# Stage change of a two-layer graph-attention kernel in a new order

## The chip, the cores and the metric

The kernel runs on the 8 cores of one Trainium2 chip. Each core works on 16 of the 128 graphs, in 4 groups of 4, and the cores exchange nothing. The time is in device microseconds (us) of the slowest core. PE stands for TensorE's matmuls, DVE for VectorE, ACT for ScalarE, POOL for GpSimd and SP for SyncE, which only issues transfers here.

## The reference, cut to what matters

`x` is (128 graphs, 128 nodes, 384), `adj` is (128, 128, 128) of zeros and ones. Two residual blocks follow each other:

```
h = relu(layernorm(x));  x = x + L0(h, adj)
h = relu(layernorm(x));  x = x + L1(h, adj)
```

`L0` runs two layers of its own (A and B below). Each takes scores `h (h W_left^T)^T` above and on the diagonal and `h (h W_right^T)^T` below it, divides by sqrt(384), takes the exponential, masks with `adj`, divides by the row's sum, multiplies with `h W_lin^T + b`, and ends in a layer norm (unbiased deviation plus 1e-3, scale `a`, shift `b`) and a relu. `L1` takes scores `h h^T / sqrt(384)`, a softmax, masks with `adj`, divides by the row's sum, multiplies the part above the diagonal with `h W_left + b_left`, the part below with `h W_right + b_right`, the diagonal with `h W_self + b_self`, and ends in a layer norm and a relu.

## The kernel before, in words

**Precision.** A matrix is split into a high half (a cast by ACT) and a low half (value minus high half, by DVE or POOL), both of a type that PE multiplies fast. Each product is three matmuls: high by high, high by low, low by high. So nearly every PE result passes ACT, then DVE or POOL, before PE can use it again.

**First stage** (`l0_phase`). The groups of layers A and B are interleaved. PE's order is written out by hand in `order`, lines 169 to 187: `turn` (12 transposes of 128x128 that lay h on its side), `project` (the score projections, 6 banks, `pt_hi` and `pt_lo`), `values`, `scores`, `context`. ACT, DVE and POOL have lists of their own in the same sense (lines 524 to 608, 747 to 885, 964 to 1009); each engine works its list strictly in order, and semaphores join them. DVE's `centre` (line 630) subtracts a mean and scales, with one instruction per graph; `pt_low` (653) frees a projection's bank; `turned_low` (641, 645) gives the low half of a transposed block; `values_out` (666), `residual` (716) and `last_scores`, `last_mask_exp`, `last_e_low` (732 to 744) serve the last group by halves. Projections use three PSUM banks in a ring, so the fourth waits for the first's `pt_low`, and scores wait for the last three.

**Between the stages** all engines pass the end of one block and the start of the next. What stage two needs of stage one lies in `kept` buffers. Stage one leaves group 2 of layer B (`before_c`) without its affine step and group 3 (`tail_c`) without its normalisation. Stage two does both in gaps of its first groups.

**Second stage** (`l1_phase`, groups t = 0 to 3). Per group PE does scores (line 1267), the left values of graph 0, the turning of the cross scores (1279), the other values, the transposes of the next group (1312) and the context. Before the next scores, DVE has to finish the low halves `ht_lo` (1590). In group 0 ACT normalises `before_c` (1365), POOL multiplies it by `a` (1749), makes the masks (1824), then adds `b` (1756). The last group adds its biases by a matmul with a row of ones and the rows `bias_rows`, high half in row 0 and low half in row 32 (1286); these rows were prepared in stage one (588, 861).

The adjacency of stage two's group 0 and the x of its group 1 are loaded by SP at its start (1194, 1196); h of group 0 was laid on its side at the end of stage one.

## Time and profile before

| | us |
|---|---|
| median of 3 runs | 349.18 (349.02 to 349.3) |
| the profiled execution | 349.06 |
| span of its slowest core (3), first to last instruction | 347.3 |
| spans of the 8 cores | 345.7 to 347.3 |
| busy in the span: PE, DVE, POOL, ACT | 331.1, 265.4, 206.5, 172.1 |

The span is of one execution under the profiler, on its slowest core; 1.8 us of the execution lie around it. A row of the timeline gives start, length, engine, line, operation, output and inputs; a bracket gives the engine's idle time before it and what ended it. A matmul's shown length overlaps that of the next one.

### The profile page before, as it was taken

To read this page: it belongs to the slowest core of one execution; us is meant where nothing else is said; L and a number is where in the kernel's file an instruction comes from. 1 tells how busy PE (TensorE), PEld (TensorE's weight loads), DVE (VectorE), ACT (ScalarE), POOL (GpSimd) and SP (SyncE) were. 2 spreads that over 40 slices of the span, in tenths; PEclk is the share of its full clock that TensorE was granted. 3 is DMA by queue.
4 is the path that set the end of the run, shared out by engine and by line. 5 is a ranking of instruction groups with operands and counts; after the bars stand their busy time and mean duration, and the time that the engine had idled before them with its cause. 6 is when DMAs were issued, how large, how long until landed. Compare 5 with 4: busy or idle time off the path is not lost. (4 is left out here: it accounts for less than half of the span.)

```text
span 347.3 us, 5303 instructions; the slowest of 8 cores (345.7 to 347.3 us)
## 1 busy us (share of the span) xinstructions
PE 331.1 (95%) x1905; PEld 306.7 (88%) x1905; DVE 265.4 (76%) x567; ACT 172.1 (50%) x341; POOL 206.5 (59%) x249
## 2 busy tenths in 40 slices
PE   7999999999999999999999999979999999999990
PEld 7889879989989989989988878969989999999990
DVE  5776696747565768765868867957999889999796
ACT  1533662635439335529461779277523822846330
POOL 3114454512750893835678352639968999998961
PEclk9999999999999999999999999999999999999996
DMA  7894090020390000047200353022066010152222
GB/s 165 237 213 128 15 281 11 0 60 3 89 160 19 1 0 2 2 147 245 70 1 0 86 172 122 2 90 63 1 184 211 0 32 0 48 145 82 92 91 91
DMA packets 27337, 29.18 MB, mean 84 GB/s; under 512 B 1328, under 2 KB 27056, under 8 KB 27312
## 3 DMA queue, kind: packets, MB, share of 16 engines
q1 hardware_dynamic: 27168, 28.65, 29.0%
q8 instruction: 15, 0.25, 0.3%
q10 hardware_dynamic: 144, 0.20, 0.2%
q14 instruction: 10, 0.08, 0.1%
HBM read 23.34 MB, written 5.51 MB: 83 GB/s over the span
## 5 line engine op out<-in xcount | busy, mean ns | idle before, releaser
L932 POOL TENSOR_TENSOR val_lo<-val,val_hi 128x384 fp32r<-128x384 f32 x31 | 30.2, 982 | 41.1 <-ACT val_hi L471 40.5
L653 DVE TENSOR_TENSOR pt_lo<-pp,pt_hi 128x512 fp32r<-128x512 f32 x48 | 32.4, 683 | 27.4 <-ACT pt_hi L464 27.4
L464 ACT CAST pt_hi<-pp 128x512 fp32r<-128x512 f32 x48 | 27.9, 587 | 46.1 <-PE pp L362 46.1
L1255 PE MATMUL l_pq<-kept_w_hi,ht_split 128*128 128x384 f32 x144 | 48.9, 340 | 0.1
L1256 PE MATMUL l_pq<-kept_w_lo,ht_split 128*128 128x384 f32 x144 | 48.4, 336 | 0.0
L1257 PE MATMUL l_pq<-kept_w_hi,ht_split 128*128 128x384 f32 x144 | 48.4, 336 | 0.0
L471 ACT CAST val_hi<-val 128x384 fp32r<-128x384 f32 x32 | 16.1, 514 | 32.7 <-DVE val L666 32.5
L1255 PEld LDWEIGHTS l_pq<-kept_w_hi,ht_split 128*128 128x128 f32 x144 | 27.1, 188 | 0.5 <-DVE l_val L1491 0.5
L1256 PEld LDWEIGHTS l_pq<-kept_w_lo,ht_split 128*128 128x128 f32 x144 | 27.1, 188 | 0.0
L1257 PEld LDWEIGHTS l_pq<-kept_w_hi,ht_split 128*128 128x128 f32 x144 | 27.1, 188 | 0.0
L1817 POOL TENSOR_TENSOR l_val_lo<-l_val,l_val_hi 128x384 fp32r<-128x384 f32 x24 | 23.7, 1014 | 1.1 <-ACT l_val_hi L1340 1.1
L940 POOL TENSOR_TENSOR eu<-um 128x512 f32<-128x512 f32 x7 | 9.0, 1292 | 24.7 <-DVE um L678 24.7
L905 POOL TENSOR_TENSOR m_right<-adj_n,after 128x512 f32<-128x512 f32 x8 | 10.8, 1345 | 21.5 <-DMA adj_n<-in_adj 21.4
L360 PE MATMUL pp<-ht_hi_a,kept_w_hi 128*128 128x512 f32 x54 | 21.4, 397 | 0.8 <-DVE pt_lo L653 0.8
L362 PE MATMUL pp<-ht_hi_a,kept_w_lo 128*128 128x512 f32 x54 | 21.3, 394 | 0.0
L361 PE MATMUL pp<-ht_lo_a,kept_w_hi 128*128 128x512 f32 x54 | 21.3, 394 | 0.0
L666 DVE TENSOR_TENSOR val<-pq,bias 128x384 f32<-128x384 f32 x32 | 16.8, 549 | 5.8 <-PE pq L362 5.7
L361 PE MATMUL pp<-ht_split,w_hi 128*128 128x512 f32 x54 | 21.1, 390 | 0.0
L362 PE MATMUL pp<-ht_split,w_lo 128*128 128x512 f32 x54 | 21.1, 390 | 0.0
L360 PE MATMUL pp<-ht_split,w_hi 128*128 128x512 f32 x54 | 21.0, 389 | 0.0
L510 ACT ACTIVATE c<-c,rsum 128x384 f32<-128x384 f32 x28 | 15.0, 616 | 5.4 <-DVE rsum L693 5.4
L618 DVE BATCH_NORM_STATS2 stats<-c 128x6 f32<-128x384 f32 x28 | 14.1, 553 | 2.7 <-ACT c L510 2.7
(248 smaller groups left out, 1068.0 us busy)
## 6 DMA issues: line engine op xcount, KB each, us to landing
xres<-in_x SPq DMA_DIRECT2D x4, 768.0 KB, 5.9
xin<-x_scratch SPq DMA_DIRECT2D x4, 768.0 KB, 6.3
xin<-in_x SPq DMA_DIRECT2D x3, 768.0 KB, 8.6
x_scratch<-xres SPq DMA_DIRECT2D x3, 768.0 KB, 3.6
adj_tr<-in_adj_t SPq DMA_DIRECT2D x8, 256.0 KB, 5.8
adj_n<-in_adj SPq DMA_DIRECT2D x8, 256.0 KB, 6.8
l_xres<-x_scratch SPq DMA_DIRECT2D x2, 768.0 KB, 7.5
out<-l_xres SPq DMA_DIRECT2D x2, 768.0 KB, 4.4
```

Source lines behind the costliest of these rows:

```text
L360: pe.matmul(out, l_hi, r_hi, start=(n == 0), stop=False)
L361: pe.matmul(out, l_hi, r_lo, start=False, stop=False)
L362: mm = pe.matmul(out, l_lo, r_hi, start=False, stop=(n == last))
L464: act.copy(pt_hi[:, m, w, :], bank[:]).then_inc(pt_hi_ready[s], 1)
L471: act.copy(val_hi[:, i, 0:H], val[:, i, :]).then_inc(val_hi_ready[s], 1)
L653: dve.tensor_tensor(pt_lo[:, m, w, :], bank[:], pt_hi[:, m, w, :].bitcast(F32), ALU.subtract).then_inc(empty, 1)
L666: dve.tensor_tensor(val[:, i, :], bank[:, 0:H], bias[:, s, :], ALU.add).then_inc(empty, 1)
L932: pool.tensor_tensor(val_lo[:, i, 0:H], val[:, i, :], val_hi[:, i, 0:H].bitcast(F32), ALU.subtract).then_inc(val_lo_ready[s], 1)
L1255: pe.matmul(out_ap, l_hi, r_hi, start=(first and n == 0), stop=False)
L1256: pe.matmul(out_ap, l_hi, r_lo, start=False, stop=False)
L1257: mm = pe.matmul(out_ap, l_lo, r_hi, start=False, stop=(n == last))
L1817: pool.tensor_tensor(val_lo[w][:, i, 0:H], val[w][:, i, :], val_hi[w][:, i, 0:H].bitcast(F32), ALU.subtract).then_inc(val_lo_ready, 1)
```

## The change

Nothing of what is computed changes. The lists of all engines do:

- **PE**: in the last round the scores of group 3, set B, come ahead of the transposes for stage two's group 0.
- **ACT**: the last group's exponentials and casts come ahead of `turned`, which is spread between them. The split of the last weight moves into the projection. The bias rows are cast for all 128 partitions in one instruction, after the first value of the last group. At the start of stage two, ACT's affine step on `before_c` is gone, and the division of `tail_c` comes after the first value's cast.
- **DVE**: in round t = 3, `centre` of c comes ahead of `centre` of xin, which goes behind the value copies; `e_low` comes ahead of `residual`. The bias subtraction moves to stage two, group 1. In the last group, scores and edges of both halves come ahead of `turned_low`. In stage two's group 0 it does `before_c`'s affine step in eight instructions, six ahead of the first value and two behind the sums of the scores. `ones` is zero apart from rows 0 and 32.
- **POOL**: the first value's low half comes ahead of the inverse deviations. Stage two starts with the masks, and its affine work on `before_c` is gone.
- **SP**: the last adjacency load of stage one goes out between a store and the wait for it. Stage two's first two loads (adjacency of group 0, x of group 1) go out in stage one, into kept buffers.

The diff, cut (semaphore and buffer declarations left out):

```diff
@@ -88,7 +88,7 @@
         adj_n = [sb(f"adj_n{s}", [P, G, S]) for s in (A, B)]
-        adj_tr = [sb(f"adj_tr{s}", [P, G, S]) for s in (A, B)]
+        adj_tr = [kept["adj_tr"], sb("adj_tr_b", [P, G, S])]
         m_left = [sb(f"m_left{s}", [P, G, S]) for s in (A, B)]
@@ -183,7 +183,7 @@
         order += [("project", B, LAST, HALVES[0]), ("context", B, LAST - 1, ()), ("project", B, LAST, HALVES[1]),
-                  ("values", B, LAST, (0,)), ("turn", A, groups, ()), ("scores", B, LAST, ()),
+                  ("values", B, LAST, (0,)), ("scores", B, LAST, ()), ("turn", A, groups, ()),
                   ("values", B, LAST, (1, 2, 3)), ("context", B, LAST, ())]
@@ -309,6 +309,10 @@
                     sp.dma_start(x2_g[t - 2], xres[:]).then_inc(x2_stored, 16)
+                    if t == LAST:
+                        sp.wait_ge(e_ready[B], LAST)
+                        load_adj(B, LAST)
                     sp.wait_ge(x2_stored, 16 * (t - 1))
@@ -316,8 +320,11 @@
                 sp.dma_start(xres[:], x_g[t - 1]).then_inc(xres_loaded, 16)
-            sp.wait_ge(e_ready[B], LAST)
-            load_adj(B, LAST)
+            sp.wait_ge(e_ready[A], groups)
+            sp.dma_start(kept["adj_tr"][:], adj_t_g[0]).then_inc(kept["adj_ready"], 16)
+            wait_turned(A, groups)
+            sp.dma_start(xin[:], x2_g[1]).then_inc(kept["x_ready"], 16)
             sp.wait_ge(l1_consts_loaded, 16 * (len(l1_consts) + 1))
@@ -581,29 +588,28 @@
                     e_high(B, t - 1)
-                    act.wait_ge(l1_consts_loaded, 16 * (len(l1_consts) + 1))
-                    act.wait_ge(rows_step, 1)
-                    for row in (slice(0, 1), slice(LOW_ROW, LOW_ROW + 1)):
-                        high = act.copy(kept["bias_rows"][row], kept["l1_consts"][0][row])
-                    high.then_inc(rows_high, 1)
             for j in ALL:
...
                     context_out(B, LAST - 1)
+                    weights_high(8)
                 elif j == KC:
                     context_scale(B, LAST - 1)
-            weights_high(8)
             val_high(B, LAST, (0,))
-            turned(A, groups)
+            act.wait_ge(l1_consts_loaded, 16 * (len(l1_consts) + 1))
+            act.copy(kept["bias_rows"][:], kept["l1_consts"][0][:])
             last_exponential(0)
+            last_exponential(1)
             last_e_high(0)
+            turned(A, groups, (0,))
+            last_e_high(1)
             val_high(B, LAST, (1,))
-            last_exponential(1)
+            turned(A, groups, (1,))
             val_high(B, LAST, (2,))
-            last_e_high(1)
+            turned(A, groups, (2,))
             val_high(B, LAST, (3,))
@@ -749,8 +755,10 @@
             dve.memset(val_lo[:, :, H:HV].bitcast(F32), 0.0).then_inc(consts_set, 1)
-            dve.memset(kept["ones"][:].bitcast(F32), 1.0)
-            dve.memset(kept["bias_rows"][:].bitcast(F32), 0.0).then_inc(rows_step, 1)
+            dve.memset(kept["ones"][:].bitcast(F32), 0.0).then_inc(rows_step, 1)
+            dve.wait_ge(rows_step, 1)
+            for row in (0, LOW_ROW):
+                dve.memset(kept["ones"][row:row + 1].bitcast(F32), 1.0)
             dve.wait_ge(consts_set, 1)
@@ -844,43 +852,37 @@
                     pt_low(B, t - 1, ALL[KC:])
-                    centre(2, t + 1, xin, z_ready[A])
                     centre(A, t, c[A], z_ready[B])
...
                     values_out(B, t - 1, (1, 2, 3))
+                    centre(2, t + 1, xin, z_ready[A])
+                    e_low(B, t - 1)
                     residual(t - 2)
-                    e_low(B, t - 1)
                 if 2 <= t < LAST:
                     residual(t - 2)
-            def bias_rows():
-                low = slice(LOW_ROW, LOW_ROW + 1)
-                dve.wait_ge(rows_high, 1)
-                dve.tensor_tensor(kept["bias_rows"][low], kept["l1_consts"][0][low], kept["bias_rows"][low].bitcast(F32), ALU.subtract)
-            bias_rows()
             for j in ALL:
...
                     inverse_sums(B, LAST - 1)
+                elif j == KC:
+                    weights_low(8)
             values_out(B, LAST, (0,))
             moments(B, LAST - 1, c[B], c_scaled[B])
-            weights_low(8)
             last_scores(0)
-            turned_low(A, groups, (0,))
+            last_scores(1)
             last_mask_exp(0)
-            turned_low(A, groups, (1,))
+            last_mask_exp(1)
             last_e_low(0)
             values_out(B, LAST, (1,))
-            last_scores(1)
+            last_e_low(1)
+            turned_low(A, groups, (0,))
             values_out(B, LAST, (2,))
-            last_mask_exp(1)
+            turned_low(A, groups, (1,))
             values_out(B, LAST, (3,))
-            last_e_low(1)
             last_values_low()
@@ -1005,8 +1007,9 @@
             masks(B, LAST)
+            values_low(B, LAST, (0,))
             sigma_inverse(B, LAST - 1)
-            values_low(B, LAST, (0, 1, 2))
+            values_low(B, LAST, (1, 2))
 def l1_phase(nc, kept, x, x2, adj_t, out):
@@ -1187,20 +1192,17 @@
             def iteration(t):
-                if t < groups - 2:
-                    if t >= 1:
-                        wait_front(sp, t - 1)
+                if 1 <= t < groups - 2:
+                    wait_front(sp, t - 1)
                     sp.dma_start(xin[:], x_g[t + 1]).then_inc(x_loaded, 16)
-                if t == 0:
-                    sp.dma_start(adj_tr[:], adj_t_g[0]).then_inc(adj_loaded, 16)
                 if t < groups - 1:
...
                 if t == 0:
-                    sp.wait_ge(before_step, 6)
+                    sp.wait_ge(before_step, 2 * G + 1)
                     sp.dma_start(x_g[groups - 2], tail_x[:]).then_inc(x2_stored, 16)
@@ -1283,6 +1285,7 @@
                 if t == groups - 1:
+                    pe.wait_ge(bias_split, 1)
                     pe.matmul(bank[:, 0:H], kept["ones"][:], kept["bias_rows"][:, w, :], start=True, stop=False)
@@ -1358,13 +1361,6 @@
                 table = jobs(t)
-                if t == 0:
-                    act.wait_ge(before_step, 2)
-                    for i in range(G):
-                        z = act.activation(before_c[:, i, 0:H], before_c[:, i, 0:H], ACT.Identity,
-                                           scale=before_inv[:, 3, i:i + 1], bias=before_inv[:, 2, i:i + 1])
-                    z.then_inc(before_step, 1)
                 crosses(table)
@@ -1372,14 +1368,15 @@
                 ex.then_inc(e_ready, 1)
-                if t == 0:
-                    act.wait_ge(tail_rsum_step, 2)
-                    for i in range(G):
-                        divided = act.activation(tail_c[:, i, 0:H], tail_c[:, i, 0:H], ACT.Copy, scale=tail_rsum[:, 1, i:i + 1])
-                    divided.then_inc(tail_divided, 1)
                 highs = [job[1:] for job in value_order(t) if job[0] == "val" and job[1] != SELF]
                 for n_done, (w, i) in enumerate(highs):
+                    if t == 0 and n_done == 1:
+                        act.wait_ge(tail_rsum_step, 2)
+                        for graph in range(G):
+                            divided = act.activation(tail_c[:, graph, 0:H], tail_c[:, graph, 0:H], ACT.Copy,
+                                                     scale=tail_rsum[:, 1, graph:graph + 1])
+                        divided.then_inc(tail_divided, 1)
                     if n_done == 1:
@@ -1513,6 +1510,18 @@
             dve.reciprocal(tail_rsum[:, 1, :], tail_rsum[:, 0, :]).then_inc(tail_rsum_step, 1)
+            def before_centre():
+                for i in range(G):
+                    dve.scalar_tensor_tensor(before_c[:, i, 0:H], before_c[:, i, 0:H], before_mv[:, i, 0:1], a1[:], ALU.subtract,
+                                             ALU.mult).then_inc(before_step, 1)
+            def before_scale(graphs):
+                dve.wait_ge(before_step, G)
+                for i in graphs:
+                    dve.scalar_tensor_tensor(before_c[:, i, 0:H], before_c[:, i, 0:H], before_inv[:, 3, i:i + 1], b1[:], ALU.mult,
+                                             ALU.add).then_inc(before_step, 1)
             def sum_scores(t, table):
@@ -1554,8 +1563,13 @@
                     moments(END, t - 1, c[(t - 1) % 2])
+                else:
+                    before_centre()
+                    before_scale((0, 1))
                 value_out(LEFT, 0, table)
                 sum_scores(t, table)
+                if t == 0:
+                    before_scale((2, 3))
                 for i in range(1, G):
@@ -1572,12 +1586,16 @@
                 context_low(t)
+                if t == 1:
+                    low_row = slice(LOW_ROW, LOW_ROW + 1)
+                    dve.tensor_tensor(kept["bias_rows"][low_row], bias[low_row], kept["bias_rows"][low_row].bitcast(F32),
+                                      ALU.subtract).then_inc(bias_split, 1)
                 if t == 0:
...
                     moments(TAIL, 0, tail_c)
-                    dve.wait_ge(before_step, 5)
+                    dve.wait_ge(before_step, 2 * G)
                     dve.scalar_tensor_tensor(tail_x[:], before_c[:, :, 0:H], 0.0, tail_x[:], ALU.max, ALU.add).then_inc(before_step, 1)
@@ -1736,26 +1754,6 @@
         def _(pool):
-            def before_bias():
-                pool.tensor_tensor(before_inv[:, 1, :], before_inv[:, 3, :], before_mv[:, :, 0], ALU.mult).then_inc(before_step, 1)
-                pool.wait_ge(before_step, 1)
-                pool.tensor_tensor(before_inv[:, 2, :], before_inv[:, 1, :], num[:, RECIP, :], ALU.mult).then_inc(before_step, 1)
-            def before_times_a():
-                pool.wait_ge(before_step, 3)
-                for i in range(G):
-                    done = pool.tensor_tensor(before_c[:, i, 0:H], before_c[:, i, 0:H], a1[:], ALU.mult)
-                done.then_inc(before_step, 1)
-            def before_plus_b():
-                pool.wait_ge(before_step, 4)
-                for i in range(G):
-                    done = pool.tensor_tensor(before_c[:, i, 0:H], before_c[:, i, 0:H], b1[:], ALU.add)
-                done.then_inc(before_step, 1)
             def inverse(n, step0):
@@ -1896,12 +1894,8 @@
                 last_inverse(3)
-            before_bias()
-            before_times_a()
             pool.wait_ge(consts_set, 1)
             masks(0)
-            before_plus_b()
             for t in range(groups - 1):
```

## Rows read from the trace of the kernel before

**Rows 1.** The page, section 1: busy time, share of the span, instructions.

```profile
PE 331.1 (95%) x1905; PEld 306.7 (88%) x1905; DVE 265.4 (76%) x567; ACT 172.1 (50%) x341; POOL 206.5 (59%) x249
```

**Rows 2.** The timeline of PE, 190 to 231 us: start, length, what, [idle before <-releaser].

```profile
190.83 0.28 PE L362 MATMUL pq<-pt_hi,ht_split 128*128 128x256 f32 x1
191.75 1.53 PE L351 MATMUL pp<-ident,c 128*128 128x128 f32 x12 [0.64 <-DVE c L630]
...
207.21 0.50 PE L360 MATMUL pp<-ht_hi_a,w_hi 128*128 128x512 f32 x1 [0.80 <-DVE pt_lo L653]
...
215.17 1.47 PE L351 MATMUL pp<-ident,xin 128*128 128x128 f32 x12
...
227.88 0.44 PE L360 MATMUL pq<-val_hi,eu_hi 128*128 128x386 f32 x1 [1.17 <-DVE eu_lo L744]
...
230.04 1.67 PE L1267 MATMUL l_pp<-ht_split 128*128 128x256 f32 x12 [0.83 <-PEq L64]
```

**Rows 3.** The timeline of PE in the second stage.

```profile
232.77 0.34 PE L1256 MATMUL l_pq<-kept_w_lo,ht_split 128*128 128x384 f32 x1
232.94 0.34 PE L1257 MATMUL l_pq<-kept_w_hi,ht_split 128*128 128x384 f32 x1
233.35 0.70 PE L1279 MATMUL l_pp<-ident,l_u_cross 128*128 128x128 f32 x4
...
251.43 1.53 PE L1312 MATMUL l_pp<-ident,xin 128*128 128x128 f32 x12 [0.20 <-ACT xin L1346]
...
258.02 1.66 PE L1267 MATMUL l_pp<-ht_split 128*128 128x256 f32 x12 [0.61 <-DVE ht_split L1590]
```

**Rows 4.** The timeline of DVE ahead of the transposes at 191.75.

```profile
186.29 3.85 DVE L630 TENSOR_SCALAR xin<-xin,mv_in,inv_in 128x384 f32<-128x384 f32 x4
```

**Rows 5.** The timeline of DVE around the last projection.

```profile
198.77 2.26 DVE L716 SCALAR_TENSOR_TENSOR xres<-c,xres 128x1536 f32<-128x1536 f32 x1
202.87 0.83 DVE L683 TENSOR_TENSOR eu_lo<-eu,eu_hi 128x512 fp32r<-128x512 f32 x1 [1.84 <-ACT eu_hi L481]
205.10 1.35 DVE L861 TENSOR_TENSOR bias_rows<-l_bias,bias_rows 1x1152 fp32r<-1x1152 f32 x1 [1.40 <-ACT bias_rows L588]
206.46 0.69 DVE L653 TENSOR_TENSOR pt_lo<-pp,pt_hi 128x512 fp32r<-128x512 f32 x1
```

**Rows 6.** The timeline of POOL: masks of the first layer's last group.

```profile
212.09 1.29 POOL L905 TENSOR_TENSOR m_right<-adj_n,after 128x512 f32<-128x512 f32 x1 [7.66 <-DMA adj_n<-in_adj]
```

**Rows 7.** The timeline of DVE at the end of the first layer.

```profile
226.84 0.99 DVE L744 TENSOR_TENSOR eu_lo<-eu,eu_hi 128x256 fp32r<-128x256 f32 x1
227.75 0.55 DVE L722 TENSOR_TENSOR val_lo<-val,val_hi 128x384 fp32r<-128x384 f32 x1
```

**Rows 8.** The timeline of ACT at the start of the second stage.

```profile
230.53 2.51 ACT L1365 ACTIVATE c<-c,inv_b 128x384 f32<-128x384 f32 x4 [0.81 <-POOL inv_b L1743]
```

**Rows 9.** The timeline of POOL at the start of the second stage.

```profile
236.70 1.22 POOL L1824 TENSOR_SCALAR_AFFINE_SELECT l_m_lr<-l_adj_tr 128x512 f32<-128x512 f32 x2
237.89 2.29 POOL L1756 TENSOR_TENSOR c<-c,b 128x384 f32<-128x384 f32 x2
```

**Rows 10.** The timeline of POOL and DVE late in the second stage.

```profile
334.42 1.01 POOL L1860 TENSOR_TENSOR l_zc<-l_zc,l_gamma 128x384 f32<-128x384 f32 x1
...
334.42 1.43 DVE L1644 SCALAR_TENSOR_TENSOR l_c<-l_c,l_mv,l_gamma 128x384 f32<-128x384 f32 x1
...
342.42 0.61 DVE L1644 SCALAR_TENSOR_TENSOR l_c<-l_c,l_mv,l_gamma 128x384 f32<-128x384 f32 x1
```

**Rows 11.** The timeline of DVE in the second stage's group 0.

```profile
233.32 0.56 DVE L1491 TENSOR_TENSOR l_val<-l_pq,l_bias 128x384 f32<-128x384 f32 x1 [2.70 <-PE l_pq L1257]
...
238.02 1.43 DVE L1531 TENSOR_TENSOR l_et<-l_e,l_m_lr 128x512 f32<-128x512 f32 x1 [1.81 <-POOL l_m_lr L1824]
```

**Rows 12.** The timeline of DVE in the second stage's group 1.

```profile
275.77 0.56 DVE L1491 TENSOR_TENSOR l_own<-l_pq,l_bias 128x384 f32<-128x384 f32 x1 [0.96 <-PE l_pq L1257]
...
279.96 1.29 DVE L1590 SCALAR_TENSOR_TENSOR ht_split<-l_pp,ht_split 128x512 fp32r<-128x512 f32 x2 [0.33 <-ACT ht_split L1395]
```

More of the change, by code:

```diff
@@ L134, in l0_phase @@
         l1_consts_loaded = sem("l1_consts_loaded")
-        rows_high, rows_step = sem("rows_high"), sem("rows_step")
+        rows_step = sem("rows_step")
         x_loaded, xres_loaded, x2_stored = sem("x_loaded"), sem("xres_loaded"), kept["x2_stored"]
@@ L443, in _, with turned @@
         def _(act):
-            def turned(s, g):
-                for k in range(KC):
+            def turned(s, g, chunks=range(KC)):
+                for k in chunks:
                     bank, full, empty, use = bank_of("ht", s, g, k)
@@ L1048, in l1_phase @@
         xres = sb("xres", [P, G, H])
-        adj_tr = sb("adj_tr", [P, G, S])
+        adj_tr = kept["adj_tr"]
         m_lr = sb("m_lr", [P, 2, G, S])
@@ L1082, in l1_phase @@
         consts_set = sem("consts_set")
-        x_loaded, xres_loaded, adj_loaded, tail_loaded = sem("x_loaded"), sem("xres_loaded"), sem("adj_loaded"), sem("tail_loaded")
+        x_loaded, adj_loaded = kept["x_ready"], kept["adj_ready"]
+        xres_loaded, tail_loaded = sem("xres_loaded"), sem("tail_loaded")
         x2_stored, out_stored = kept["x2_stored"], kept["out_stored"]
@@ L1092, in l1_phase @@
         et_hi_ready, et_lo_ready = sem("et_hi_ready"), sem("et_lo_ready")
+        bias_split = sem("bias_split")
         val_hi_ready, val_lo_ready = sem("val_hi_ready"), sem("val_lo_ready")
@@ L1925, in build @@
             "inv": sb("inv_b", [P, 4, G]),
-            **{name: ctx.enter_context(nc.semaphore(name)) for name in ("x2_stored", "out_stored", "last_stored", "final_stored")},
+            **{name: ctx.enter_context(nc.semaphore(name)) for name in ("adj_ready", "x_ready", "x2_stored", "out_stored", "last_stored", "final_stored")},
             "bias_rows": sb("bias_rows", [P, 3, H], F32R),
@@ L1929, in build @@
             "adj_diag": sb("adj_diag", [P, x.shape[0]]),
+            "adj_tr": sb("adj_tr", [P, G, P]),
             "ident": sb("ident", [P, P]),
```

## The prediction

> **What bounds the kernel now.** I read the page first: TensorE (PE) is busy 331.1 of 347.3 us [rows 1], so almost nothing can be gained that is not one of its pauses. A change of order adds no matmul and removes none. I then listed PE's waits and read its timeline around each pause, from the last layer's end through the first group of the second stage [rows 2, 3]. The reader is to see, in each bracket, how long PE was idle and whose result ended it. Six places lie where the diff touches the code:
>
> - before the transposes of group 3, set B, 0.64 us for VectorE's (DVE's) centring;
> - in the last projection, 0.80 us for DVE's pt_lo;
> - in the last context, 1.17 us for DVE's eu_lo;
> - at the stage change, 0.83 us in which every engine goes through the block's end;
> - in stage two, 0.20 us before the first transposes, for ScalarE's (ACT's) xin, and 0.61 us before the next scores, for DVE's low halves;
> - without a bracket, the turning of the cross scores at 233.35: the matmul before it starts at 232.94 and such matmuls follow each other every 0.17 us (232.77 to 232.94), so it is 0.24 us late.
>
> A bracket understates the loss, because a matmul's shown length overlaps the next one: 0.34 us long, 0.17 us apart. So 0.17 us is added to a bracket after a 384-column matmul. After the scores I add 0.16 (0.28 long, and 0.11 to 0.12 apart by the same ratio, 256 columns to 384). The first instruction after a pause is also longer, 0.44 against 0.34 us, 0.10 more [rows 2, 3].
>
> **Part 1: centring of c ahead of xin in L0's last round.** DVE centres xin first, and that takes 3.85 us beside GpSimd (POOL) [rows 4]; the centring of c, for which PE waits, begins only at 190.1. Reversed, c's four instructions start at 186.3 and end by 190.14 even if they take xin's whole 3.85 us. PE's last score starts at 190.83, so the wait disappears: 0.80 us. The xin centring moves behind the value copies. Only the transposes at 215.17 use it [rows 2], more than 10 us later.
>
> **Part 2: bias rows out, residual behind e_low.** On DVE the bias subtraction waited 1.40 us for ACT's two one-row copies and ran 1.35; pt_lo followed at 206.46 to 207.15, and PE started at 207.21 [rows 2, 5]. Now both pieces are gone from there, but the residual of 2.26 us, which ran before eu_lo, stands between eu_lo and pt_lo. Everything ahead of it moves 0.8 us up with part 1: eu_lo starts at 202.87 - 0.8 = 202.1, takes 0.83, the residual 2.26 and pt_lo 0.69 [rows 5], which ends at 205.9. PE wants it at 207.21 - 0.97 - 0.8 = 205.4. So at the late end 0.4 us of the pause stays. At the early end nothing stays: eu_lo waits for a chain through GpSimd's masking, which until now ran beside the residual and now runs beside shorter instructions. I take the early end: 0.80 + 0.17 = 0.97 us gained, low end 0.6. The third weight's low half, a subtraction over as many columns as the bias rows (so 1.35 us), moves in before the fifth pt_lo, and the scores start only after the sixth. It ends within about 0.2 us of PE's need by this schedule. So 0 to 0.5 us is at risk, and I take 0.1.
>
> On the SP queue, the adjacency load of the last group now goes out beside the store of the residual instead of behind it and behind the xres load. Its masks began at 212.09, when the transfer had landed, and take 1.29 us and a second instruction [rows 6]. They are wanted for the first scores, about 216, so there are some 2 us to spare. Loading stage two's adjacency and x early costs SP two issues with nobody behind them.
>
> **Part 3: scores and edges before transposes.** The twelve transposes at 215.17, 1.47 us as shown, stand ahead of the scores [rows 2]. With scores first, the edge chain gets that time, and DVE no longer mixes turned_low into it. In the old order the second half's eu_lo ran at 226.84 to 227.83 [rows 7] and PE waited 1.17. In the new order the scores start at 215.17 - 1.7 = 213.5, take 36 x 0.12 = 4.3 us and end at 217.8. Masking, sum, exponential, edges, cast and subtraction, six steps of at most 1.0 us [rows 7], bring the last eu_lo to 222 or 223. PE needs it at 227.88 - 1.34 - 1.7 = 224.8, so that wait goes entirely. What is late next is the last value: copy, cast and val_lo, 0.55 us each by val_lo's row [rows 7] with the handing over, need about 1.8 us from the last product, and PE is there after three contexts of three matmuls, 1.5 us; so 0.1 to 0.3 us stays. Gain 1.17 + 0.17 - 0.2 = 1.14 us, low end 0.8. The 0.83 us at the stage change stays; its end is set by ACT's last copy of a context, which follows PE.
>
> **Part 4: the affine step on DVE, masks at once.** ACT spent 2.51 us at the start of stage two on c [rows 8]; without it, it copies the cross scores as they land, so the 0.24 us goes. The mask input is there at the start, so POOL's masks, at 236.70 before [rows 9], stand ready 1.3 us after the start. DVE gets eight two-tensor instructions over 128x384. The nearest rows are L1644: 0.61 us alone, 1.43 us where it starts together with a POOL multiplication [rows 10]. I take 0.61, since POOL does only 1.22 us of masks [rows 9] and then waits for casts: 4.9 us. What covers them is DVE's own idle time, 2.70 before the first value and 1.81 before the masking, 4.5 us; and the masking's two like instructions, the first of which took 1.43 us while POOL added b to c [rows 9, 11], should fall to about 0.7 each, 1.4 us less together, as that addition is gone from POOL. Net DVE is 1.0 us earlier at the point from which its chain ran to the late ht_lo. PE waited 0.61 + 0.17 there, so that goes, and with POOL freed of eight instructions the inverse and ACT's centring come earlier, so 0.20 + 0.17 goes too. Sum 0.24 + 0.37 + 0.78 = 1.39; DVE's lead shrinks to about 0.6 where it must wait for PE's right-hand values, so I take 1.3. Bounds: none gained, or all of it.
>
> Row against rule: rows 10 show this instruction at 0.61 or 1.43 us, and rows 11 the masking slowed in the same way. The Trainium skill (SBUF — State Buffer, "Who interferes with whom") says that a VectorE instruction with two SBUF inputs and a GpSimd one that reads SBUF exclude each other for the whole instruction. By that rule this part cannot be free while the masks run: up to both of them, 1.2 us, would be added, which uses up DVE's lead and would bring the sum down by 0.3 us or so.
>
> The bias subtraction lands in stage two's group 1, 1.35 us, behind et_lo. DVE waits 0.96 and 0.33 us there [rows 12], 1.29 together, so it costs nothing; without that cover it would cost 1.35. Its high half, now one cast by ACT over as many columns as a weight's, runs while ACT waits for the last scores' sums, and POOL's first low half goes ahead of inverses that only stage two uses: nothing for either. The start of the kernel loses a memset, in front of a wait for x: nothing.
>
> **Sum.** 0.80 + 0.97 - 0.10 + 1.14 + 1.30 = 4.11, and 0.10 each for four pauses that vanish, 0.4: 4.5 us. The profiled execution took 349.06 us (span 347.3), 0.12 below the median, so 349.18 - 4.5 = **344.7 us**.
>
> **Rivals.**
> 1. *DVE remains the bound in stage two's first group.* The diff gives the busiest helper there 4.9 us more. If the covers are not additive, ht_lo stays as late after the stage change as now: 1.4 us less gained, 346.1. For: DVE has to wait for PE's values anyway. Against: 4.5 us of idle just before. Chance 0.20.
> 2. *The last projection pays.* The residual and the split weights push pt_lo, the pause in it stays (0.97) and a new one before the scores opens (0.5): 346.2, and with the late last value of part 3 (0.34) 346.5. For: 0.2 us of slack. Against: it takes both late ends. Chance 0.10.
> 3. *The change doesn't do what it says*: the vanished pauses return as waits further on, say the same DVE-POOL-ACT chain that delays later transposes, 349.2. Against: that chain hangs on PE's own results, not on a fixed time. Chance 0.04.
> 4. *Slower:* all eight instructions at 1.43 us, 11.4 against 5.9 us of room (4.5 and 1.4): DVE 5.5 us late at ht_lo, PE with it, against 3.2 us gained in the first layer: 351.5. It turns slower from a mean of 1.14 us each ((5.9 + 3.2) / 8). For: rows 10 show such a price. Against: POOL would have to be busy throughout, and its own affine work has just been taken away. Chance 0.06.
>
> **How the numbers follow.** The forecast's chance is 0.60. Its bounds are 343.8, with the 0.4 us of leftovers that I charged gone and up to 0.5 of the stage change's 0.83 with them, and 345.5, with the low ends of parts 2 and 3 (0.37 and 0.34). The range 343.8 to 346.8 takes in rivals 1 and 2 and leaves about 0.15 out. 0.2% of this time is 0.7 us, about what a measurement tells from nothing. Faster by that: 0.60 + 0.20 + 0.10 = 0.90; within it 0.04; slower 0.06.
>
> **What would show it.** PE's timeline: no bracket before the c transposes; none in the last projection; scores before the xin transposes; at most 0.3 us in the last context; first cross turning directly behind the ninth matmul; none before the first transposes; under 0.2 before the scores of group 1. DVE's timeline: eight instructions near 0.6 us, masking at 0.7 each. Wrong would be: a bracket for masks or adjacency before the last scores are summed, ht_lo still behind PE, or a total outside the range with all these in place.

## The result and the profile after

The changed kernel takes **348.27 us** (median of 9 runs, 347.46 to 348.98) against 349.3 us (349.02 to 349.97, 9 runs) for the one before. The ratio is 0.9965, 95% interval 0.9956 to 0.9973: 1.2 us faster, where 4.5 were predicted. It lies outside the predicted range. The profiled execution took 347.46 us. Its slowest core, 4, spans 345.7 us; the eight spans are 343.4 to 345.7. In three executions (382.78 us of the kernel before, 371.24 of E1, 387.19 of E4) one die ran slower at a lower clock, and the ratios leave them out.

The page answers to [rows 1] with this line, and below it stands the first line of its chain that ended last:

```profile
PE 331.7 (96%) x1905; PEld 309.6 (90%) x1905; DVE 267.6 (77%) x576; ACT 169.0 (49%) x336; POOL 198.7 (57%) x239
...
DVE 10%; PE 10%; POOL 10%; issue 2%; ACT 1%; DVEq 0%; POOLq 0%
```

PE is as busy as before and POOL has 8 us less to do, yet POOL's share of the chain is 10%, where it was 3%. An engine with less work has moved onto the path. PE's timeline on core 4 shows the place:

```profile
189.98 1.47 PE L358 MATMUL pp<-ident,c 128*128 128x128 f32 x12
...
224.84 0.41 PE L367 MATMUL pq<-val_hi,eu_hi 128*128 128x386 f32 x1 [0.24 <-issue]
226.44 1.66 PE L1269 MATMUL l_pp<-ht_split 128*128 128x256 f32 x12 [0.83 <-PEq L64]
229.52 0.60 PE L1281 MATMUL l_pp<-ident,l_u_cross 128*128 128x128 f32 x4
247.12 1.47 PE L1315 MATMUL l_pp<-ident,xin 128*128 128x128 f32 x12
253.12 1.67 PE L1269 MATMUL l_pp<-ht_split 128*128 128x256 f32 x12 [0.30 <-DVE ht_split L1608]
...
302.50 2.22 PE L1315 MATMUL l_pp<-ident,xin 128*128 128x128 f32 x12 [2.19 <-ACT xin L1349]
...
309.70 1.48 PE L1269 MATMUL l_pp<-ht_split 128*128 128x256 f32 x11
```

The brackets of [rows 2, 3] that the change aimed at are gone or small. But ahead of group 2's transposes in stage two stands a pause of 2.19 us, where the kernel before has 0.28, and those transposes take 2.22 us where they took 1.53. Cutting core 4 at these instructions gives the account; each number is the difference of two start times, and the last column is the first experiment's kernel:

| stretch on core 4, us | before | after | E1 |
|---|---|---|---|
| start of the c transposes | 190.60 | 189.98 | 189.40 |
| to stage two's first scores | 38.29 | 36.46 | 36.47 |
| to group 1's scores | 28.75 | 26.68 | 26.66 |
| to group 2's transposes | 47.72 | 49.38 | 47.71 |
| to group 2's scores | 5.61 | 7.20 | 5.60 |
| to the wait for a late l_val_lo | 26.54 | 26.52 | 26.50 |

Up to group 1's scores 4.5 us are won: 0.6 ahead of the c transposes, 1.8 from there to stage two, and 2.1 in its group 0. Then 1.66 us are lost up to group 2's transposes, and 1.59 behind them. What is left is 1.3 us.

Two of these numbers hold more than the change of order. The 0.6 is small because cores 4 to 7 of this execution have a granted clock of 0.81 to 0.86 from 20 to 30 us, with no bracket of PE's there. Their c transposes start at 189.98 to 190.56, those of cores 0 to 3 at 188.78 to 189.97. The 2.1 has a part from the early load: on core 4 of the kernel before, POOL's masks waited for the adjacency of stage two's group 0.

```profile
236.31 1.22 POOL L1824 TENSOR_SCALAR_AFFINE_SELECT l_m_lr<-l_adj_tr 128x512 f32<-128x512 f32 x2 [0.70 <-DMA l_adj_tr<-in_adj_t]
```

Cores 2, 3 and 5 had no such wait, took 28.02, 27.98 and 27.99 us from stage two's first scores to group 1's instead of 28.75, and gain 1.3. Cores 0, 6 and 7 waited 0.30, 0.26 and 0.82 us and took 28.33, 28.31 and 28.83.

**The second loss is TensorE's clock.** Busy time by windows; the fourth value after the colon is the granted clock:

```profile
core 0: us, PE busy (x), PEclk, DMA share, GB/s
...
300.00:305.00 5.00, 3.28 (x23) 1.00 0.42 93
305.00:310.00 5.00, 5.00 (x35) 1.00 0.75 228
...
core 4: us, PE busy (x), PEclk, DMA share, GB/s
...
300.00:305.00 5.00, 2.81 (x16) 0.82 0.08 23
305.00:310.00 5.00, 5.00 (x27) 0.84 0.89 261
```

0.82 and 0.84 mean that part of these windows ran at 1.2 GHz, right behind a pause of 2.19 us. Core 0 has the same pause and kept 2.4 GHz. Cores 1 to 4 lost the clock and took 7.15 to 7.21 us from the transposes to the next scores; cores 0 and 5 to 7 took 5.60 or 5.61, like all cores before.

**The first loss comes through POOL.** Group 2's transposes wait for ACT's centring of xin, and that for a chain of four-column instructions on POOL. POOL on core 4:

```profile
268.70 0.81 POOL L1761 TENSOR_TENSOR l_inv<-l_inv,l_mv 128x4 f32<-128x4 f32 x1
269.58 1.31 POOL L1763 TENSOR_TENSOR l_inv<-l_inv,num 128x4 f32<-128x4 f32 x1
270.85 3.73 POOL L1815 TENSOR_TENSOR l_val_lo<-l_val,l_val_hi 128x384 fp32r<-128x384 f32 x4
...
275.83 3.65 POOL L1809 TENSOR_TENSOR c<-c,b 128x384 f32<-128x384 f32 x4
279.44 5.44 POOL L1176 TENSOR_TENSOR l_zc<-l_zc,l_gamma 128x384 f32<-128x384 f32 x4
284.96 3.94 POOL L1184 TENSOR_TENSOR l_zc<-l_zc,l_beta 128x384 f32<-128x384 f32 x4
...
295.58 1.72 POOL L1768 TENSOR_TENSOR l_inv<-l_mv,num 128x4 f32<-128x4 f32 x1
297.39 1.87 POOL L1759 TENSOR_TENSOR l_inv<-l_inv,num 128x4 f32<-128x4 f32 x1
299.33 0.30 POOL L1761 TENSOR_TENSOR l_inv<-l_inv,l_mv 128x4 f32<-128x4 f32 x1
299.71 0.20 POOL L1763 TENSOR_TENSOR l_inv<-l_inv,num 128x4 f32<-128x4 f32 x1
```

and DVE on the same core:

```profile
269.48 1.35 DVE L1591 TENSOR_TENSOR bias_rows<-l_bias,bias_rows 1x1152 fp32r<-1x1152 f32 x1
...
295.06 2.19 DVE L1560 SCALAR_TENSOR_TENSOR l_xres<-l_zc,l_xres 128x1536 f32<-128x1536 f32 x1
```

No row of POOL's in this stretch has a bracket: it has no idle time in which a delay could be made up. The instruction at 269.58 handles four columns. It took 0.20 us in the kernel before and takes 1.31 here; it ends at 270.89, when DVE's one-partition bias subtraction ends (270.83). Later the inverse for xin, for which ACT's centring at 299.95 waits, meets DVE's residual at 295.06. Its four rows take 4.28 us from 295.58 to the next instruction at 299.86; before, they took 3.73 (298.99 to 302.72). The kernel before, POOL on core 4:

```profile
274.11 0.20 POOL L1765 TENSOR_TENSOR l_inv<-l_inv,num 128x4 f32<-128x4 f32 x1
...
298.99 0.20 POOL L1770 TENSOR_TENSOR l_inv<-l_mv,num 128x4 f32<-128x4 f32 x1
...
302.72 3.80 POOL L1817 TENSOR_TENSOR l_val_lo<-l_val,l_val_hi 128x384 fp32r<-128x384 f32 x4
```

Counted from group 1's scores, xin's inverse starts 42.46 us later in the change and 41.35 later before (295.58 - 253.12 and 298.99 - 257.64), so it is 1.11 us late. That is the block. Its own rows add 0.55, and 1.66 is what PE lost.

The rule that the prediction weighed against part 4 bears on this place. The Trainium skill (SBUF — State Buffer, "Who interferes with whom") has a VectorE instruction with two SBUF inputs and a GpSimd one that reads SBUF exclude each other for a whole instruction. The trace agrees: 0.20 us became 1.31 beside a 1.35 us instruction.

### The profile page after: what moved, and what is told of

It is laid out like the page before. It is cut to its first block and busy times, and to the rows that moved or that the text cites. A ratio compares the mean times of both kernels' runs of the same rounds, so it can differ in the third digit from the quotient of the medians.

```text
span 345.7 us, 5308 instructions; the slowest of 8 cores (343.4 to 345.7 us)
## 1 busy us (share of the span) xinstructions
PE 331.7 (96%) x1905; PEld 309.6 (90%) x1905; DVE 267.6 (77%) x576; ACT 169.0 (49%) x336; POOL 198.7 (57%) x239
## 5 line engine op out<-in xcount | busy, mean ns | idle before, releaser
L942 POOL TENSOR_TENSOR eu<-um 128x512 f32<-128x512 f32 x7 | 10.2, 1453 | 25.6 <-DVE um L684 25.6
```

## The experiments

The theory after the comparison: the subtraction in group 1 holds up POOL's full queue by 1.1 us; everything behind it meets other DVE instructions than before, so xin comes some 1.7 us late; and the pause of 2.1 us costs TensorE its clock on part of the cores. Rivals: part 4's eight instructions set off the pause; DVE's lost time matters and not the meeting with POOL; the new order as a whole causes it.

**E1: the subtraction back in stage one,** behind the last group's first scores.

```diff
             last_scores(0)
+            low_row = slice(LOW_ROW, LOW_ROW + 1)
+            dve.wait_ge(rows_high, 1)
+            dve.tensor_tensor(kept["bias_rows"][low_row], kept["l1_consts"][0][low_row], ...)
             last_scores(1)
...
-                if t == 1:
-                    dve.tensor_tensor(kept["bias_rows"][low_row], ...).then_inc(bias_split, 1)
```

> The kernel after, with the 1.35 us bias subtraction taken out of stage two's group 1 and put behind DVE's first last_scores in stage one, where POOL has slack. Theory (POOL's queue is the bound from group 1 on, and the subtraction, though it covers one partition, held POOL up by about 1.1 us while the inverse was being made): the pause before group 2's transposes falls from 2.1 us to about 1.0, the clock stays at full rate behind it, and the time falls to 346 to 347 us. Rival (the pause comes from DVE's own longer list): DVE had slack of 1.3 us there, so the pause stays near 2.1 us and the time at 348.3.

344.46 us, 0.987 of the kernel before (0.9855 to 0.9885): one instruction moved gains 3.3 us over the changed kernel by the two ratios (3.8 by the medians, which come from different comparisons; below, distances to E1 are given in both ways, medians first). POOL on core 4:

```profile
269.00 0.20 POOL L1761 TENSOR_TENSOR l_inv<-l_inv,num 128x4 f32<-128x4 f32 x1
...
277.71 3.93 POOL L1179 TENSOR_TENSOR l_zc<-l_zc,l_gamma 128x384 f32<-128x384 f32 x4
281.73 5.33 POOL L1187 TENSOR_TENSOR l_zc<-l_zc,l_beta 128x384 f32<-128x384 f32 x4
...
293.88 0.20 POOL L1766 TENSOR_TENSOR l_inv<-l_mv,num 128x4 f32<-128x4 f32 x1
```

The inverse is at 0.20 us again, the gamma and beta rows at 3.9 and 5.3 where the change had 5.4 and 3.9. The pause is 0.27 to 0.28 us, and the last column of the table above shows every later stretch at its old length. The gain is larger than expected, for a pause of about 1.0 us was to stay: both losses, 1.66 and 1.59 us, vanish.

**E2: POOL relieved in group 1.** The shift b of stage two's x2 for group 3 is left out, but for four columns; that is 3.65 us of POOL's work, and the subtraction stays where the change has it.

```diff
-                for i in range(G):
-                    done = pool.tensor_tensor(tail_c[:, i, 0:H], tail_c[:, i, 0:H], b1[:], ALU.add)
+                pool.tensor_tensor(tail_c[:, 0, 0:4], tail_c[:, 0, 0:4], b1[:, 0:4], ALU.add)
```

> The kernel after, where POOL's addition of b to group 3's tail in group 1 (four instructions, 3.65 us) is cut to four columns of one graph; this leaves out the shift b in the last group of x2. Theory (POOL's queue is the bound): POOL reaches group 2's inverse 3.6 us sooner, the pause of 2.1 us before the transposes is gone or below 0.3, the clock does not fall, and the time is 344.5 to 345.3. Rival (DVE or ACT set the pause): nothing moves by more than 0.3 us.

343.86 us, 0.9858 (0.9845 to 0.9872), pause 0.27 us on core 4. The collision is still there (the four-column row takes 1.30 us), and harmless once POOL's queue has room behind it.

**E3: the inverse for xin earlier in POOL's list,** between the second and third low half of group 2.

```diff
                 for i in range(G):
                     value_low(LEFT, i, t)
-                front_inverse(t)
+                    if t == 2 and i == 1:
+                        front_inverse(t)
+                if t < 2:
+                    front_inverse(t)
```

> The kernel after, with group 2's front inverse on POOL put between the second and third left low half instead of behind the fourth. Theory: the moments are there at 293.3 and POOL takes them at 295.6 only; two low halves of 0.9 us less ahead of them shorten the pause by about 1.8 us, to 0.3; the clock stays; 345 to 346 us. Rival (the inverse is slow because DVE's residual blocks POOL and not because of its place): it gains under 0.7 us, since the inverse still meets DVE's right-hand values and residual.

344.66 us, 0.988 (0.9867 to 0.9894), pause 0.29 us on core 4, with the collision at 1.30 us again. So the pause hangs on when POOL gets to this inverse. The low halves that it overtook come later: PE's late wait for l_val_lo, the last row of the table, is 0.76 us here, and 0.29 in E1.

**E4: the pause filled.** 34 transposes of the identity, whose results nobody reads, ahead of group 2's.

```diff
+                if t == 2:
+                    first, _ = open_bank(("ht", 0), table)
+                    for _ in range(34):
+                        pe.transpose(first[:, 0:S], ident[:], ident[:])
                 pe.wait_ge(z_ready[FRONT], t + 1)
```

> The kernel after, with 34 transposes of the identity into the bank that the next transposes overwrite, issued by PE while it waits for group 2's xin (34 x 0.055 = 1.9 us of the pause of 2.1). The pause itself stays. Theory (the pause also costs clock: on four of eight cores the granted clock was 0.82 to 0.87 in 300 to 305 us and the stretch from the transposes to the next scores took 7.2 us and not 5.6): that stretch takes 5.6 us on all cores and the time falls by up to 1.6 us, to 346.7 to 347.5. Rival (the clock falls for another reason, not the pause): the stretch still takes 7.2 us on some cores and the time is 348.3 or a little more.

PE on core 4:

```profile
299.63 3.87 PE L1314 MATMUL l_pp<-ident 128*128 128x128 f32 x34
303.34 1.47 PE L1319 MATMUL l_pp<-ident,xin 128*128 128x128 f32 x12
308.89 1.59 PE L1269 MATMUL l_pp<-ht_split 128*128 128x256 f32 x12
```

The 34 take 3.71 us, twice what the expectation had reckoned and more than the pause, so the real transposes start later than in the changed kernel. But from them to the scores it is 5.55 us, where core 4 had 7.20, and the windows show a clock of 1.00. 347.43 us, 0.9959 (0.9945 to 0.9972). That is not to be told from the changed kernel, as the filler gives back most of what the clock saves; what it shows is that the 1.6 us follow from the pause.

**E5: part 4 undone in the changed kernel** (ACT and POOL do the affine step again, on the old lists), **and E8: part 4 undone in E1's kernel.**

```diff
-                    before_centre()
-                    before_scale((0, 1))
...
-                if t == 0:
-                    before_scale((2, 3))
...
+            before_bias()
+            before_times_a()
             pool.wait_ge(consts_set, 1)
             masks(0)
+            before_plus_b()
```

> The kernel after with the affine step of before_c back on ACT and POOL, bias subtraction left in group 1. Theory (POOL's queue from group 1 on hangs on DVE's centring at the end of group 0, so a later group 0 means a smaller pause later): part 4 undone costs 1.4 us in group 0; the collision still costs about 1.1 us on POOL and shifts the phases, so a pause of 1 to 2 us stays before group 2's transposes: 347.5 to 350. Rival (the pause was caused by PE being ahead through part 4): the pause falls to 0.3 us and the time to 346.

> e1 with the affine step of before_c back on ACT and POOL and POOL's masks between them (part 4 undone, loads still early). By the prediction's own terms part 4 is worth 1.3 to 1.4 us: 345.8 to 346.2. Rival A (it was worth nothing in the end, as the POOL queue took it back later): 344.5. Rival B (DVE's added 4.9 us hurt): under 344.

E5: 348.79 us, 1.0006 (0.9998 to 1.0015), pause 2.18 us on core 4 (1 to 2 were expected) and the inverse at 1.31. Part 4 does not cause the pause. E8: 345.62 us, 0.992 (0.9904 to 0.9936), 1.2 or 1.7 us above E1. E5 and E8 were timed together and differ only in the place of the subtraction, which is worth 3.2 us by these medians and 3.0 by the ratios. The old brackets are back in its timeline of PE:

```profile
247.21 1.53 PE L1317 MATMUL l_pp<-ident,xin 128*128 128x128 f32 x12 [0.21 <-ACT xin L1351]
253.81 1.66 PE L1272 MATMUL l_pp<-ht_split 128*128 128x256 f32 x12 [0.59 <-DVE ht_split L1607]
```

**E7: DVE's time without the meeting.** E1's kernel, and in the subtraction's old place three statistics instructions over the bias with one SBUF input, 1.47 us together.

```diff
                 context_low(t)
+                if t == 1:
+                    for part in range(3):
+                        dve.bn_stats(stats[TAIL][:, part, :], bias[:, part, :])
```

> The kernel with the bias subtraction in stage one (e1), and in its old place in group 1 three bn_stats over 384 columns of the bias into a tile that nobody reads then: some 1.45 us of DVE, but with one SBUF input instead of two. Theory (the subtraction cost POOL its access, not DVE its time): POOL's inverse instruction stays at 0.2 us, the pause before group 2's transposes stays at 0.3 us, 344.3 to 344.8. Rival (what counts is DVE's longer list at that place): the pause comes back to about 2 us and the time is 347.5 to 348.3.

POOL and PE on core 0:

```profile
269.12 0.20 POOL L1764 TENSOR_TENSOR l_inv<-l_inv,num 128x4 f32<-128x4 f32 x1
...
277.94 5.44 POOL L1179 TENSOR_TENSOR l_zc<-l_zc,l_gamma 128x384 f32<-128x384 f32 x4
```

```profile
301.07 1.53 PE L1317 MATMUL l_pp<-ident,xin 128*128 128x128 f32 x12 [1.43 <-ACT xin L1351]
```

344.81 us, 0.9895 (0.9882 to 0.9907). The block of 1.1 us is gone, as the theory has it: the inverse takes 0.20 us beside 1.47 us of DVE. But the pause is 1.43 us, where the theory wanted about 0.3. These 1.47 us of DVE's time by themselves shift the later meetings: gamma takes 5.44 us, as in the changed kernel, and so does xin's inverse.

```profile
294.16 1.72 POOL L1769 TENSOR_TENSOR l_inv<-l_mv,num 128x4 f32<-128x4 f32 x1
...
298.43 3.71 POOL L1816 TENSOR_TENSOR l_val_lo<-l_val,l_val_hi 128x384 fp32r<-128x384 f32 x4
```

Its rows take 4.27 us (294.16 to 298.43), 3.71 in E1 (293.88 to 297.59). From group 1's scores to group 2's transposes it is 48.40 us, 0.69 more than in E1. So both the theory and its rival hold in part: of the 1.66 us, some 0.7 come with DVE's time, by the shift of phase, and some 1.0 with POOL's block. The bracket overstates its share, as PE gets to the pause 0.5 us earlier than in E1. At 1.43 us no core lost its clock, and the time is only 0.35 or 0.9 us above E1's.

**E6: E1 and E3 together** (both edits above).

> e1 and e3 together: bias subtraction in stage one, and group 2's inverse between the second and third left low half. Theory: each alone has brought the pause to 0.3 us, and what is left of it is DVE's moments and ACT's centring; so both together give up to 0.3 us more, 344.2 to 344.5, or the same. Rival (two unequal causes that add up): 343.5 or less.

344.33 us, 0.9879 (0.9866 to 0.9892). The pause before group 2's transposes has no bracket at all any more, and the time is E1's. What is won there is paid back: on core 4 the transposes come 0.45 us earlier than in E1 (47.26 against 47.71 us from group 1's scores), and from them to the late wait for l_val_lo it takes 0.42 more (32.52 against 32.10), with that wait at 0.76 us as in E3.

**E9: the bias rows' edits alone, on the kernel before.**

```diff
-            act.wait_ge(rows_step, 1)
-            for row in (slice(0, 1), slice(LOW_ROW, LOW_ROW + 1)):
-                high = act.copy(kept["bias_rows"][row], kept["l1_consts"][0][row])
...
-            bias_rows()
...
+                if t == 1:
+                    dve.tensor_tensor(kept["bias_rows"][low_row], ...).then_inc(bias_split, 1)
```

> The kernel before, with the edits of the bias rows alone: the copy of all rows in stage one's end, and the subtraction in group 1 of stage two, on the old order of everything else. If the subtraction beside GpSimd is what spoils stage two whatever the order around it, it takes 0.97 us out of stage one's last projection, and gives it back: GpSimd's chain to group 2's layer inputs comes 1 to 2 us later, the pause before group 2's transposes is 1.5 to 2.3 us, the clock falls on some cores, and the time is 348.8 to 350. If the damage needs the new order's earlier start of stage two (the phases between VectorE and GpSimd there), the pause stays under 0.6 us and the time is 347.6 to 348.2 against 348.6 to 349.3 for the kernel before.

PE on core 4, the slowest:

```profile
228.34 2.80 PE L1260 MATMUL l_pp<-ht_split 128*128 128x256 f32 x12 [0.83 <-PEq L64]
...
305.89 1.85 PE L1306 MATMUL l_pp<-ident,xin 128*128 128x128 f32 x12 [2.08 <-ACT xin L1340]
```

350.81 us, 1.005 (1.0024 to 1.0075): slower than before, and above the expected range. The first row shows that core 4 also lost clock at the stage change (0.84 and 0.81 from 225 to 235 us), as core 1 did in the kernel before. On core 0, stage two begins at 227.40 (before 228.58, so about what the prediction gave part 2), and from group 1's scores to group 2's transposes it takes 49.38 us. That is the length which the change has on core 4 (before: 47.70 on this core). The pause is 2.07 to 2.20 us on all cores. Cores 2 and 4 lost the clock behind it (0.66 and 0.70 from 305 to 310 us) and span 348.6 and 349.1 us, the others 345.9 to 346.8. So the new order is not needed for the damage, and by itself this edit is a loss.

**E10: part 3 undone in E1's kernel** (the turn ahead of the last scores, ACT's and DVE's lists with it), **and E11: part 1 undone in E1's kernel.**

```diff
-                  ("values", B, LAST, (0,)), ("scores", B, LAST, ()), ("turn", A, groups, ()),
+                  ("values", B, LAST, (0,)), ("turn", A, groups, ()), ("scores", B, LAST, ()),
```

```diff
+                    centre(2, t + 1, xin, z_ready[A])
                     centre(A, t, c[A], z_ready[B])
...
                     values_out(B, t - 1, (1, 2, 3))
-                    centre(2, t + 1, xin, z_ready[A])
```

> The version with the bias subtraction in stage one, with part 3 undone: the turn is again ahead of the last scores on TensorE, and ScalarE's and VectorE's lists follow it. If part 3 is worth what the prediction gave it (the first group's start no longer waits for the transposes' evictions), the time is 0.9 to 1.3 us above that of the version with all parts (which took 344.46), 345.3 to 345.8, and brackets of about 0.6 and 0.8 us stand again in the last group of stage one. If the scores' early place only moved that wait to the barrier, it is within 0.3 us of 344.5.

> The version with the bias subtraction in stage one, with part 1 undone: in each group with two turns VectorE centres the next layer input ahead of this one's c again. If part 1 is worth what the prediction gave it, the bracket before c's transposes is back at 0.6 to 0.9 us and the time is 345.1 to 345.5, 0.6 to 0.9 us above the version with all parts. If the later transposes of the group catch up with it, the time stays within 0.3 us of 344.5.

E11: 345.36 us, 0.9904 (0.9891 to 0.9917), 0.9 or 1.2 us above E1, with brackets of 0.65 and 0.70 before the c transposes. E10: 346.57 us, 0.9938 (0.9925 to 0.9951), 2.1 or 2.4 us above E1 and more than expected. Its cores differ. PE on core 4:

```profile
224.90 0.45 PE L367 MATMUL pq<-val_hi,eu_hi 128*128 128x386 f32 x1 [1.43 <-DVE eu_lo L748]
227.05 2.90 PE L1270 MATMUL l_pp<-ht_split 128*128 128x256 f32 x12 [0.83 <-PEq L64]
...
255.01 1.66 PE L1270 MATMUL l_pp<-ht_split 128*128 128x256 f32 x12
```

and on core 5:

```profile
226.98 1.67 PE L1270 MATMUL l_pp<-ht_split 128*128 128x256 f32 x12 [0.83 <-PEq L64]
...
253.67 1.66 PE L1270 MATMUL l_pp<-ht_split 128*128 128x256 f32 x12 [0.30 <-DVE ht_split L1604]
```

Both have the same two pauses, and both reach the stage change at the same time. On core 4 the twelve scores behind the second pause take 2.90 us as shown instead of 1.67, and group 1's come 27.96 us after them instead of 26.69. That is the clock again, this time at the stage change (0.67 from 225 to 230 us), and 1.3 us of the distance to E1. Cores 1, 6 and 7 show the same. Group 3's edges in time are worth more than the wait that one reads.

## Why the prediction was wrong

**Right in the main up to group 1's scores.** In stage one the stretch from the c transposes is 1.83 us shorter, and the wait before them is gone; the prediction had 2.0 for parts 2 and 3 (0.97 - 0.10 + 1.14). Undone in E1's kernel, part 1 costs 0.9 or 1.2 us (predicted 0.80), part 3 costs 0.95 us on core 0 up to the stage change (37.42 against 36.47 us; predicted 1.14) and more where the clock falls, part 4 costs 1.2 or 1.7 us by the times, and 1.34 by core 4's timeline (28.00 against 26.66 us from stage two's first scores to group 1's; predicted 1.3). DVE's timeline has the eight instructions at 5.14 us together (predicted 4.9):

```profile
226.94 2.85 DVE L1515 SCALAR_TENSOR_TENSOR c<-c,mv_b,a 128x384 f32<-128x384 f32 x4
229.83 1.15 DVE L1522 SCALAR_TENSOR_TENSOR c<-c,inv_b,b 128x384 f32<-128x384 f32 x2
...
232.93 1.14 DVE L1522 SCALAR_TENSOR_TENSOR c<-c,inv_b,b 128x384 f32<-128x384 f32 x2
...
234.46 1.34 DVE L1540 TENSOR_TENSOR l_et<-l_e,l_m_lr 128x512 f32<-128x512 f32 x1
235.72 0.68 DVE L1541 TENSOR_TENSOR l_et<-l_e,l_m_lr 128x512 f32<-128x512 f32 x1
```

Small misses in it: the first masking stayed at 1.34 us where 0.7 were expected, as it now meets POOL's l_val_lo (234.23 to 235.25 on core 4), and the bracket before group 1's scores is 0.30 where under 0.2 was expected. Neither reached the sum. What the prediction weighed against part 4, up to 1.2 us beside the masks, came to about half a microsecond: four instructions took 2.85 us there, the other four 2.29. The early load was given no gain, and it took away POOL's wait of 0.26 to 0.82 us on four cores. And the forecast's upper bound adds up to 345.4, not 345.5.

**The step that failed** is the paragraph on the bias subtraction: "DVE waits 0.96 and 0.33 us there [rows 12], 1.29 together, so it costs nothing". The cover on DVE was there, and the price was looked for on DVE alone. The instruction has two SBUF inputs, and the prediction had just weighed against part 4 that such an instruction and one of POOL's can shut each other out. It did not ask the same of the one that lands where POOL has no idle time. The term was put at nothing; it measured 1.1 us on POOL, 1.66 us on PE, and 1.6 us more by the clock, 3.3 together, which is also the distance between the ratios of E1 and of the change. With that one instruction elsewhere the time is 344.46 us. That this is so near the forecast 344.7 is in part luck, as the gain of the early load and the clock at the stage change stood in none of its terms.

**Rival 3** named the mechanism ("the same DVE-POOL-ACT chain that delays later transposes", 349.2 us) and got a chance of 0.04. What was held against it, that this chain hangs on PE's own results and not on a fixed time, is what fell. It hangs on how long POOL's queue is, and on which of DVE's instructions POOL's small ones meet. **Rivals 1, 2 and 4** did not come: no wait for ht_lo beyond 0.30 us, no bracket in the last projection, the eight instructions at 0.64 us each.

**The clock** stood in none of the prediction's terms. It also had a gain to offer that was not priced. In the kernel before, the pauses of 1.17 and 0.83 us around the stage change cost core 1 its clock (its scores there take 2.69 us, on core 0 they take 1.67); there the 1 us was swallowed by waits further on, for both cores reach group 1's scores at 256.8 to 256.9. In E10 these later waits are gone, and nothing swallows it.

What stays open: why some cores lose the clock behind the same pause and others keep it, and what lowered it on cores 4 to 7 from 20 to 30 us. The split of the 1.66 us into 1.0 of block and 0.7 of phase rests on E7 alone, that is on one other kind of instruction in the same place.

## What to carry to other kernels

An instruction that is moved into an engine's idle time has to be priced on the engine that shares its memory access as well: look at what that other engine runs in those microseconds, and whether its row has a bracket behind it. When several waits are removed at once, list the next consumer of every chain that did not get shorter by as much (here POOL's: on core 4 it is done with xin's inverse 2.9 us earlier, 299.86 against 302.72, where PE comes 4.5 earlier). And a pause on TensorE can cost more than its length: 2.1 us here took 1.6 more on half of the cores.

## What the runs showed of the hardware

- **A one-partition instruction blocks too.** 1x1152 on DVE held a 128x4 instruction of POOL from 0.20 to 1.31 us. Three one-input statistics instructions over the same bias, 1.47 us together, left it at 0.20.
- **The clock by executions.** A core's mean granted clock over an execution tells that it lost clock somewhere, not where: in the profiled execution of the change it is 0.988 or less on cores 1, 2 and 4, which lost it behind the pause, on cores 5 to 7, which lost it from 20 to 30 us only, and not on core 3 (0.989), which took 7.18 us behind the pause. With this said, it is 0.988 or less in 20 of 36 executions of cores 0 to 3 of the changed kernel (35 of 36 of cores 4 to 7), 42 of 88 of E5 and 17 of 56 of E9 (all three with the pause of 2.1 us), in 12 of 40 of E10 (1.43 and 0.83 us, close together) and in 95 of 296 of the kernel before in the three comparisons with the experiments (1.17 and 0.83). It is so in none of 272 of the other seven kernels and E7, whose longest pauses from the c transposes on are 0.83 us and, in E7, 1.43 us alone.
- **Only part of the cores lose it,** behind pauses equal within 0.14 us in each execution: 4 of 8 in the profiled executions of the change and of E5, 2 of 8 in E9's. As the slowest core sets the time, one is enough.
- **Transposes of the identity kept it.** With 34 of them in the pause, none of 32 core executions has 0.988 or less, and the stretch behind it is 5.55 us.
